# Four chained layers on one core: the group norm of the RWKV layers done channel-major without transposes, the decay product split by columns, two jobs exchanged and PSUM buffers assigned anew

### Which function is being tuned?

```python
xa = _ln(x, ln1_w, ln1_b)
sx = shifted(xa) - xa
xxx = tanh((xa + sx * maa_x) @ maa_w1)                  # five mixes: k, w, v, r, g
xk, xw, xv, xr, xg = xa + sx * (maa_stack + xxx @ maa_w2)
w = exp(-exp(time_decay + tanh(xw @ td_w1) @ td_w2))    # td_w1 is 512 x 64
r, k, v = xr @ Wr.T, xk @ Wk.T, xv @ Wv.T               # 32 heads of 16
g = silu(xg @ Wg.T)
# per token: a = k v^T; out = r (u*a + s); s = a + w*s
m, va = mean(og), var(og)                               # over the 16 channels of each head
og = (og - m) / sqrt(va + 1e-5) * gn_w + gn_b
x1 = x + og * g @ Wo.T
xc = _ln(x1, ln2_w, ln2_b)
rr = sigmoid(xr2 @ Wfr.T); kk = square(relu(xk2 @ Wfk.T))   # xr2, xk2: token-shift mixes of xc
return x1 + rr * (kk @ Wfv.T)
```

### Which lines change?

The mean over a head is taken out of the recurrence's output ahead of time: Wv and the initial states are centred once (16 matmuls of Wv's rows with the centring matrix per layer, and three VectorE operations on the states in the first layer), so oP has zero mean per head. The group norm then stays channel-major: ScalarE squares oP (V_SQUARE), C_OT is 4 matmuls with a matrix of 1/16, ScalarE makes the inverse deviation as Ln and Exp, and VectorE scales and gates in 8 operations of 128 x 256. C_GNT and V_ROOT no longer exist. The 64 columns of the decay product in A_PD1 are computed as two groups of 32. A_XR stands ahead of D_FV on TensorE and VectorE. The jobs' PSUM buffers are assigned anew, with tables of their own for steps -1, 0 and 1. ScalarE's evacuation of D_FR moves from slot 3 to slot 4. Some waits at the start of a layer (on `ready`) move to where the values are used. In the diff below, weights are also permuted to the order of the recurrence.

```diff
-JOBS = (A_XK, G_PG, D_XT, A_PK, C_OT, D_FR, A_XV, D_FK, A_XW, A_PV, C_GNT, D_FV, A_XR, A_PD1, C_WO, A_PD2, A_PR,
-        A_XG, F_XT, A_CF, F_W1) = range(21)
+JOBS = (A_XK, G_PG, D_XT, A_PK, C_OT, D_FR, A_XV, D_FK, A_XW, A_PV, A_XR, D_FV, A_PD1, C_WO, A_PD2, A_PR,
+        A_XG, F_XT, A_CF, F_W1) = range(20)
 NJ = len(JOBS)
 
-(E_XT, E_FR, E_FK, E_FV) = EARLY = tuple(range(21, 25))
+(E_XT, E_FR, E_FK, E_FV) = EARLY = tuple(range(20, 24))
 KIND = {E_XT: D_XT, E_FR: D_FR, E_FK: D_FK, E_FV: D_FV}
-LAST_JOBS = (G_PG, D_XT, C_OT, D_FR, C_GNT, C_WO, D_FK, D_FV, E_XT, E_FK, E_FR)
-END_JOBS = (C_OT, D_FV, C_GNT, C_WO, E_XT, E_FK, E_FR, E_FV)
-BUFFER = {A_XK: 0, G_PG: 1, D_XT: 0, A_PK: 1, C_OT: 0, D_FR: 1, A_XV: 0, D_FK: 1, A_XW: 0, A_PV: 1, C_GNT: 0, D_FV: 1,
-          A_XR: 0, A_PD1: 1, C_WO: 0, A_PD2: 1, A_PR: 0, A_XG: 1, F_XT: 0, A_CF: 1, F_W1: 0}
-LAST_BUFFER = {G_PG: 1, D_XT: 0, C_OT: 1, D_FR: 0, C_GNT: 1, C_WO: 1, D_FK: 0, D_FV: 1, E_XT: 0, E_FK: 1, E_FR: 0}
-END_BUFFER = {D_FV: 1, C_OT: 0, C_GNT: 0, C_WO: 0, E_XT: 1, E_FK: 0, E_FR: 1, E_FV: 0}
-
-BEHIND = {**{j: 2 for j in (D_XT, D_FR, D_FK, D_FV)}, **{j: 1 for j in (C_OT, C_GNT, C_WO)}, G_PG: 0,
+LAST_JOBS = (G_PG, D_XT, C_OT, D_FR, C_WO, D_FK, D_FV, E_XT, E_FK, E_FR)
+END_JOBS = (C_OT, D_FV, C_WO, E_XT, E_FK, E_FR, E_FV)
+BUFFER = {A_XK: 0, G_PG: 1, D_XT: 0, A_PK: 1, C_OT: 0, D_FR: 1, A_XV: 0, D_FK: 1, A_XW: 0, A_PV: 1, A_XR: 0, D_FV: 1,
+          A_PD1: 0, C_WO: 1, A_PD2: 0, A_PR: 1, A_XG: 0, F_XT: 1, A_CF: 0, F_W1: 1}
...
-PE_SLOTS = [[A_XK, G_PG], [D_XT, A_PK, C_OT], [], [D_FR], [A_XV], [D_FK], [A_XW], [A_PV, C_GNT], [],
+PE_SLOTS = [[A_XK, G_PG], [D_XT, A_PK], [C_OT], [D_FR], [A_XV], [D_FK], [A_XW], [A_PV], [],
+            [A_XR, D_FV, A_PD1, C_WO], [], [A_PD2], [A_PR, A_XG], [F_XT, A_CF], [], [F_W1]]
...
+ACT_SLOTS = [[], [G_PG, D_XT], [V_SQUARE, A_PK, C_OT], [], [D_FR], [D_FK], [], [A_PV], [], [], [A_PD1], [A_PD2],
-DVE_SLOTS = [[A_XK], [G_PG, D_XT], [], [V_ROOT, C_OT], [A_XV], [], [A_XW], [], [C_GNT], [D_FV, A_XR],
+DVE_SLOTS = [[A_XK], [G_PG, D_XT], [], [], [C_OT, A_XV], [], [A_XW], [], [], [A_XR, D_FV],
...
-NEWTON = 3
-ROOT_STEPS = 2 + 3 * NEWTON
...
+FIRST_BUFFERS = {t: {j: i % 2 for i, j in enumerate(j for j in JOBS if in_step(t, j))} for t in (-1, 0, 1)}
+
+
 def buffer(t, j):
 
-    return {B - 1: LAST_BUFFER, B: END_BUFFER}.get(t, BUFFER).get(j)
+    return {**FIRST_BUFFERS, B - 1: LAST_BUFFER, B: END_BUFFER}.get(t, BUFFER).get(j)
...
+                        for i in range(2):
+                            sp.dma_start(v_rows_of[i], w["WvT"].rearrange("(o p) n -> p o n", p=P)[:, 2 * i:2 * i + 2, :])\
+                                .then_inc(s["weights_v"], 16)
...
-                        pe.wait_ge(s["o_read"], up_to(n, NC, NC))
-                        for tt in range(TT):
-                            for c in range(NC):
-                                m = pe.matmul(dt_[:, tt, c * P:(c + 1) * P], oP[:, c, tt * P:(tt + 1) * P], centre[:, :],
-                                              start=True, stop=True)
-                    elif j == C_GNT:
-                        pe.wait_ge(s["gn_scaled"], up_to(n, 1, 1))
-                        m = transposes_cm(dc, tm(c1))
+                        pe.wait_ge(s["squared"], up_to(n, 1, 1))
+                        for c in range(NC):
+                            m = pe.matmul(dc[:, c, :], mean[:, :], cm(c0)[:, c, :], start=True, stop=True)
...
-                            pe.matmul(dt_[of_decay, 0, 0:T], td1[:, c, :], cm(mixed_in(st, 2))[:, c, :],
-                                      start=(c == 0), stop=(c == NC - 1))
+                            for half in range(2):
+                                rows = slice(DM * half, DM * half + DM)
+                                pe.matmul(dt_[rows, 0, 0:T], td1[:, c, rows], cm(mixed_in(st, 2))[:, c, :],
+                                          start=(c == 0), stop=(c == NC - 1))
...
+                def centre_v_weights():
+
+                    pe.wait_ge(s["weights_v"], up_to(layer, 32, 32))
+                    for i, dst in enumerate(centred_out):
+                        for half in range(2):
+                            rows = slice((2 * i + half) * P, (2 * i + half + 1) * P)
+                            for o in range(NC):
+                                m = pe.matmul(dst[:, half, o * P:(o + 1) * P], v_rows_of[o // 2][:, o % 2, rows],
+                                              centre[:, :], start=True, stop=True)
+                        m.then_inc(s["wv_made"], 1)
...
+                        if j == V_SQUARE and st.mid:
+                            n = st.n(1)
+
+                            wait(act, s["x_mid"], up_to(n, 1, 0))
+                            if products and st.first_t == 1:
+                                act.wait_ge(s["prod_stored"], 16 * 4)
+                            act.wait_ge(s["o_read"], up_to(n, NC, NC))
+                            act.activation(cm(c0), oP[:, :, :], ACT.Square).then_inc(s["squared"], 1)
...
-                        act.activation(tm(c0), dt_[:, :, :], ACT.Square).then_inc(s["squared"], 1)
-                    elif j == C_GNT:
-                        for c in range(NC):
-                            m = act.activation(dc[:, c, :], dc[:, c, :], ACT.Identity,
-                                               bias=par[:, GNB, c:c + 1], scale=par[:, GNW, c:c + 1])
-                        m.then_inc(s["gn_affine"], 1)
+                        act.activation(cm(c1), dc, ACT.Ln, bias=k["eps"][:, 0:1]).then_inc(s["log_var"], 1)
+                        act.wait_ge(s["log_var"], up_to(n, 1, 1))
+                        act.activation(c1[:, :], c1[:, :], ACT.Exp, scale=-0.5).then_inc(s["inv_dev"], 1)
...
+                                act.wait_ge(s["wv_made"], up_to(layer, 2, i + 1))
+                                act.activation(wv[:, 2 * i:2 * i + 2, :], centred_out[i], ACT.Copy)\
+                                   .then_inc(s["wv_centred"], 1)
...
+                def centre_states():
+
+                    heads = s0[:, :, :, :].rearrange("p b c j -> p (b c) j")
+                    dve.tensor_reduce(s0_mean, heads, AX, ALU.add).then_inc(s["s0_centred"], 1)
+                    dve.wait_ge(s["s0_centred"], 1)
+                    dve.tensor_scalar(s0_mean, s0_mean, -1.0 / S, None, ALU.mult).then_inc(s["s0_centred"], 1)
+                    dve.wait_ge(s["s0_centred"], 2)
+                    dve.tensor_tensor(heads, heads, s0_mean.unsqueeze(2).broadcast_to([P, B * NC, S]), ALU.add)\
+                       .then_inc(s["s0_centred"], 1)
...
-                    if j == V_ROOT:
-                        if st.mid:
-                            n = st.n(1)
-                            dve.wait_ge(s["squared"], up_to(n, 1, 1))
-                            dve.tensor_reduce(hvar, c0[:, :].rearrange("p (h j) -> p h j", j=S), AX, ALU.add)\
-                               .then_inc(s["hvar"], 1)
-                            dve.wait_ge(s["hvar"], up_to(n, 1, 1))
-                            dve.tensor_scalar(hve, hvar, 1.0 / S, EPS, ALU.mult, ALU.add).then_inc(s["hve"], 1)
-                            dve.wait_ge(s["hve"], up_to(n, 1, 1))
-                            inverse_root(s["hrs"], n, hve, hvar, hrs)
...
-                        dve.wait_ge(s["hrs"], up_to(n, ROOT_STEPS, ROOT_STEPS))
-                        if in_step(st.first_t, D_XT):
-                            dve.wait_ge(s["dense"], st.job(D_XT))
-                        dve.tensor_tensor(c1[:, :].rearrange("p (h j) -> p h j", j=S),
-                                          dt_[:, :, :].rearrange("p s (h j) -> p (s h) j", j=S),
-                                          hrs.unsqueeze(2).broadcast_to([P, TT * NC * HT, S]),
-                                          ALU.mult).then_inc(s["gn_scaled"], 1)
-                    elif j == C_GNT:
-                        dve.wait_ge(s["gn_affine"], up_to(n, 1, 1))
+                        dve.wait_ge(s["inv_dev"], up_to(n, 1, 1))
+                        for c in range(NC):
+                            m = dve.scalar_tensor_tensor(out=cm(c1)[:, c, :], in0=oP[:, c, :], scalar=derived[:, 4, c:c + 1],
+                                                         in1=cm(c1)[:, c, :], op0=ALU.mult, op1=ALU.mult)
+                        m.then_inc(s["gn_scaled"], 1)
+                        dve.wait_ge(s["gn_scaled"], up_to(n, 1, 1))
                         dve.wait_ge(s["g"], up_to(n, 1, 1))
-                        dve.scalar_tensor_tensor(out=cm(c0), in0=dc, scalar=0.5, in1=gT[1 - q][:, :, :],
-                                                 op0=ALU.mult, op1=ALU.mult).then_inc(s["gated"], 1)
+                        for c in range(NC):
+                            m = dve.scalar_tensor_tensor(out=cm(c0)[:, c, :], in0=cm(c1)[:, c, :],
+                                                         scalar=derived[:, 5, c:c + 1], in1=gT[1 - q][:, c, :],
```

(107 more changed lines are left out.)

27 lines of the change are left out of this document (12 added, 15 removed).

### What does the profiler show before the change?

How to read it: one execution, slowest core, us unless ns; L and a number is a source line. 1 busy time by engine, 2 the same in 40 slices (tenths; PEclk the granted TensorE clock), 3 DMA queues, 4 the chain that set the end, 5 groups by cost and what they waited for, 6 DMA issues and landing times. The chain is left out here.

```text
span 3115.6 us, 38429 instructions
## 1 busy us (share of the span) xinstructions
PE 2767.4 (89%) x13736; PEld 1778.4 (57%) x13736; DVE 1687.1 (54%) x2496; ACT 938.0 (30%) x1807; POOL 1117.3 (36%) x879
## 2 busy tenths in 40 slices
PE   5889999999798789999999999867889989997977
PEld 3456566556455466666656756535555655664545
DVE  1576787777652333434334334214777777787612
ACT  1223223322222334425334334112232232232222
POOL 1666665766440000000000000015675657565400
PEclk9989999999899899999999999988999999998989
DMA  4455444444521400000000000044444444454224
GB/s 168 150 146 145 109 130 117 119 113 117 149 70 62 184 23 16 14 30 15 16 29 1 30 23 1 7 169 113 129 138 115 123 120 115 107 129 145 70 88 155
DMA packets 136764, 288.25 MB, mean 93 GB/s; under 512 B 10992, under 2 KB 54000, under 8 KB 135552
## 3 DMA queue, kind: packets, MB, share of 16 engines
q1 hardware_dynamic: 136576, 285.74, 31.9%
HBM read 241.70 MB, written 44.02 MB: 92 GB/s over the span
## 5 line engine op out<-in xcount | busy, mean ns | idle before, releaser
L1120 DVE TENSOR_TENSOR_SCAN r_ring<-V,r_ring 128x512 f32<-128x512 f32 x512 | 594.6, 1207 | 160.3 <-ACT V L865 149.1
L939 POOL TENSOR_TENSOR r_ring<-r_ring,r_kT 128x1020 f32<-128x1020 f32 x256 | 602.5, 2353 | 0.0
L953 POOL TENSOR_TENSOR r_ring<-r_ring,r_rT 128x1024 f32<-128x1024 f32 x96 | 225.9, 2354 | 228.7 <-DVE r_ring L1120 228.7
L928 POOL TENSOR_TENSOR r_m<-r_m,r_ext 128x1024 f32<-128x1024 f32 x80 | 173.9, 2174 | 304.2 <-DVE r_m L1100 304.2
L1590 POOL TENSOR_TENSOR l_xnew<-l_xtok,l_b 128x512 f32<-128x512 f32 x16 | 19.9, 1266 | 703.9 <-DMA x_after<-l_xnew 662.4
L1304 PE MATMUL D<-l_xnT,l_w 128*128 128x256 f32 x1024 | 239.0, 388 | 12.1 <-ACT l_xnT L1571 6.0
L1382 PE MATMUL D<-l_w,l_hidden 128*128 128x512 f32 x512 | 232.1, 598 | 0.8 <-DVE l_hidden L1646 0.8
L1304 PEld LDWEIGHTS D<-l_xnT,l_w 128*128 128x128 f32 x1024 | 191.9, 192 | 64.2 <-issue 25.3
L1517 ACT ACTIVATE l_probs<-l_probs,l_small 128x512 f32<-128x512 f32 x256 | 182.4, 713 | 119.3 <-DVE l_small L1623 116.9
L1125 DVE TENSOR_TENSOR r_ring<-r_ring,O 128x1024 f32<-128x1024 f32 x160 | 195.3, 1221 | 13.4 <-ACT O L875 7.9
L710 PE MATMUL O<-r_ring,red 128*32 128x256 f32 x2048 | 166.2, 399 | 29.6 <-POOL r_ring L953 22.2
(11 more groups left out here) (208 smaller groups left out, 4770.7 us busy)
## 6 DMA issues: line engine op xcount, KB each, us to landing
r_ring<-v_rows SPq DMA_DIRECT2D x256, 512.0 KB
x_after<-r_xr SPq DMA_DIRECT2D x16, 512.0 KB, 6.9
l_w<-in_l_w SPq DMA_DIRECT2D x2, 4096.0 KB, 25.3
v_rows<-r_vb SPq DMA_DIRECT2D x256, 31.9 KB
r_xin<-in_x SPq DMA_DIRECT2D x8, 512.0 KB, 7.9
r_gc<-in_ctxT SPq DMA_DIRECT2D x8, 512.0 KB, 10.9
r_xr<-in_x SPq DMA_DIRECT2D x8, 512.0 KB, 7.9
l_xtok<-x_after SPq DMA_DIRECT2D x8, 512.0 KB, 3.7
```

The source lines that it names most:

```text
L928: pool.tensor_tensor(m, m, ext[:, :, 1:T + 1], ALU.add).then_inc(s["mixed"], 1)
L939: pool.tensor_tensor(kv[:, :, 1:T], kv[:, :, 1:T], kT[parity][:, c:c + 1, 0:T - 1].broadcast_to([P, 4, T - 1]), ALU.mult).then_inc(s["kv"], 1)
L953: pool.tensor_tensor(ring[g % RING][:, :, :], ring[g % RING][:, :, :], rT[st.parity][:, g // 4:g // 4 + 1, :].broadcast_to([P, 4, T]), ALU ...
L1120: dve.tensor_tensor_scan(half, wrep[:, :], half, 0.0, ALU.mult, ALU.add)\
```

### How fast was the old version?

| what | value |
|---|---|
| measured time, median of 3 (lowest to highest) | 3113.78 us (3111.29 to 3114.4) |
| time of the profiled execution | 3117.37 us |
| its span in the profile | 3115.6 us |
| mean granted clock of TensorE, share of full speed | 0.955 |
| TensorE busy | 2767.4 us (89%) |
| VectorE busy | 1687.1 us (54%) |
| GpSimd busy | 1117.3 us (36%) |
| ScalarE busy | 938.0 us (30%) |

### What did the forecast say?

TensorE was taken to bound the RWKV steps (busy 92.41 of 100 us). Savings of about 4.9 us a step, 78 over 16 batches, less costs left about 70: 3044 us predicted, 8 in 10 between 3010 and 3085.

### Faster or slower?

Faster: a run takes 2.3% less time than it did.

The changed kernel took 3041.22 us (median of 4, 3034.01 to 3046.24), against 3113.5 us before: a ratio of 0.9767 with a 95% interval of 0.9742 to 0.9792. The profiled execution took 3034.01 us, its span was 3032.2 us, 83.4 us less than before.

What follows compares the result with a forecast made beforehand.

Steps and rivals of the forecast that it cites:

- The new norm: Per step on TensorE: C_GNT's transposes save 1.04 us, C_OT perhaps 0.2, the wait ahead of A_XV 0.4.
- TensorE's queue sets the step: RWKV steps: work or waits leaving TensorE's queue come off the step; timely ScalarE or VectorE work is nearly free.
- The decay product: A_PD1: three overlapping 32-wide groups per chunk take about 2.3 us in all instead of 4.5, saving 2.2 a step.
- Order and buffers: A_PD1's 1.51 us wait goes with the other buffer; C_WO may wait some 0.4, so 1.1 us a step saved.
- Shorter norm chain in the last steps: Last steps, where TensorE waits more: the shorter chain gives back some of the costs; no size given.
- Table loads: ScalarE: if Ln and Tanh share no table, two 1.283 us loads a step, mostly hidden behind D_FR's seven microseconds.
- the slower ending: Table loads and D_FR's later evacuation delay D_FK's buffer 5 us or more every step; about 3130 us; slower 0.07.
- The centring at the start: Start: sixteen small matmuls per layer for Wv cost some 8 us.

### Why the total came out as forecast, and which of its terms did not

The forecast was 3044 us, and 3041.22 us was measured. That the total agreed is luck: two misses offset each other. The new norm was credited with a gain that it gave back, and the order and the buffers were worth more than twice their term.

**TensorE's queue sets the step, so what leaves it comes off the time: borne out in the main.** With the decay product made wide again and nothing else changed, the kernel took 30.5 us more; with the order and the buffers of before, 40.9 us more; with both, 82.6 us more. This is the main cause of the measured gain: TensorE's queue in the steps of the two RWKV layers became shorter and waited less. In five middle steps of the first of them TensorE was busy 456.3 us in place of 485.6. The forecast had no term for TensorE's clock, which is a part of that: in these five steps the granted clock stood at 0.50, the lower of its two levels (1.2 in place of 2.4 GHz), for about 34 us before and for about 10 us after, in stretches that begin in a wait of TensorE or shortly behind one. Counting each busy microsecond at 0.50 as half lost, an estimate, some 12 of the 32 us won there are clock; in the five steps of the second layer it is 3 of 26, and over the whole execution 16 of 83.

**The decay product, 2.2 us a step or 35 us: right in size.** A_PD1 went from 4.5 to 1.9 us, since its three 32-wide groups overlap where a 64-wide and a 32-wide product had run in turn. It was worth 30.5 us under the new order, where the longer product partly fills the 0.72 us that C_WO waits anyway, and 41.7 us under the old order (3123.8 against 3082.1). There are ten such waits of 0.72 us in the trace, 7.2 of those 11 us; that split is worked out from rows and no run isolates it.

**Order and buffers, 1.1 us a step or 18 us: mis-sized.** They were worth 40.9 us (52.1 with the decay product wide). The forecast saw only the wait ahead of A_PD1, and counted it in 16 steps. It stood in ten, 1.5 us each, and 0.72 came back ahead of C_WO, so this part gave 8 us. The forecast missed three things. A_XK, the first product of a step, shared a buffer with F_W1, the last one, and so waited for eight tanh where it needs the first ones: with the order and buffers of before put back, TensorE was idle 43.7 us ahead of its group of products over the whole execution, in the changed kernel 24.9. The first steps of a layer gain by tables of their own: without these tables alone the kernel took 3054.5 us, 13.3 us more. And with fewer waits TensorE's clock stayed up: the same 13672 matmul records were busy 2713.9 us with the old order and buffers and 2696.3 us in the changed kernel, and in five middle steps the clock stood at 0.50 for about 24 us in the one and 10 us in the other.

**The new norm, 1.64 us a step or 26 us, with more at the layers' ends: wrong.** This is the step that failed. With the new norm alone the kernel took 3123.8 us, 0.2% over the kernel before (ratio 1.0021, interval 1.0007 to 1.0035). TensorE's busy time did fall, by 6.6 us in five steps of the first RWKV layer, but only 1.8 us of that reached the time: the wait at A_XV (2.3 us) went, while longer waits ahead of F_W1 (3.1 us in place of 0.2) and waits that the profile puts to nothing (7.7 us, two waits, in place of 3.2, one) appeared. What causes the last of these stays open; the clock is not it, since it stood at 0.50 for about 34 us of these steps in both. In the second layer 5.5 of 6.8 us reached the time. The matmuls of the head statistics (C_OT) did not get shorter, 1.99 us in place of 1.95, where 0.2 had been counted. So the ten middle steps gave 7.3 us, and what turned the gain into a loss is the last steps of the layers, 18.9 us longer.

**Shorter norm chain in the last steps: the sign was wrong.** These steps grew by 7.8 and 7.9 us in the whole change. The cause is shown: the norm's eight VectorE operations have both tensor operands in SBUF, and in step 7, where GpSimd works at the same time, they took 11.7 us in place of 3.3; the scans of the recurrence queue behind them. With one operand of each in PSUM in the last two steps and nothing else changed, they took 3.3 us beside the same GpSimd work, and the kernel 3027.3 us, 13.9 us less. The new norm alone went from 3123.8 to 3107.3 us by the same edit, 0.4% under the kernel before (ratio 0.9962, interval 0.9947 to 0.9977): that is the norm's own worth, 10 us where 26 were forecast. The shorter chain itself gave nearly nothing: in the whole change without the contention the last steps are 2.4 us shorter than before in one layer and 0.1 us longer in the other. The Trainium skill, GPSIMD Engine Reference, section Specifications, says that GpSimd shares its SBUF interfaces with VectorE and that VectorE instructions with two SBUF inputs contend there. The trace agrees, with 1.46 us an operation in place of 0.41. The old form did not meet this in step 7: its gating, with one operand in PSUM, took 1.22 us for 128 x 1024 beside a GpSimd operation, against 1.20 to 1.23 over the run, and its scaling ran while GpSimd was idle.

**Table loads, two of 1.283 us a step, mostly hidden: right for the middle steps.** There are 32 of 1283 ns, one ahead of Ln and one ahead of Exp, and neither D_FK's wait for its buffer nor a wait of A_XV appears among TensorE's waits of the middle steps, so the slower ending did not come. The trace shows a load between Ln and Exp all the same and none between this Exp and the Tanh that follows, so here the exponential came from the set that also serves Tanh.

**The centring at the start, 8 us: too dear.** With the new norm alone, which contains it, the starts of the two layers were 2.3 and 1.9 us shorter than before, not longer. No row of the kernel before gave the 8 us; the matmuls took 5.8 us a layer, and in the first layer they run where TensorE had waited 6.25 us for VectorE's first mix. The waits that were moved at the start of a layer are in the same run, so what the centring costs by itself is not isolated.

### What carries over to other kernels?

Where one engine's queue sets the pace, list for each job which buffer it takes over and what the evacuation of the job before is: a job that follows a slow evacuation in the same buffer waits for all of it, even where its data are ready. Count what a wait does to the clock behind it, too. When work moves from PSUM operands to SBUF operands on VectorE, look at what GpSimd does at that moment, in the last steps as well as in the middle ones. A total that agrees with a sum proves none of its terms: put the parts back one by one.

### What did the runs show of the hardware that was not expected?

- VectorE's operations with two SBUF tensors took 0.41 us alone and 1.46 us on the mean while GpSimd ran on SBUF; GpSimd's small copies took 0.39 us in place of 0.19 in that stretch. With one operand in PSUM both ran at their usual time.
- Three 32-column groups that follow one another on TensorE took 0.48 us per chunk of 256 columns together, less than one 64-wide product took with its neighbour (1.13 us for the pair).
- 2497 matmul records were busy 456.3 us in one order and 2496 were busy 462.6 us in another, with the granted clock at 0.50 for about 10 and 24 us: a wait of TensorE can cost more than its own length, since matmuls behind it ran at the lower clock (9.14 us in place of 7.17 for 32 records of one shape).
